# Attention with a mixture of experts: result rows written by token and choice, and scores of two head pairs on 32-row strips

### What is the reference?

```
xn = layernorm(x)
# attention: 16 heads of 16, window of 128 keys, blocks of 128 queries
scores = einsum('bhnqd,bhnkd->bhnqk', qb, kb) / sqrt(16); masked softmax; times v
mixed  = gate * local + (1 - gate) * remote;   attn = mixed @ out_w + out_b
# experts: 64 experts, hidden 128, each token takes 8 of them
tidx, tw = gate(xn)                      # 8 experts and their weights per token
y = sum over experts e of w_dense[:, e] * (silu(xn @ wg[e]) * (xn @ wu[e])) @ wdn[e]
shared = silu(xn @ Ws_gate) * (xn @ Ws_up) @ Ws_down
out = x + attn + y + shared
```

### What does the change do?

Each row in `slot_rows` grows from 256 to 272 words and carries its token's eight slot numbers and its place. In the expert stage VectorE finds from these, for each slot, which choice of the token it is (`keep_meta`), and GpSimd writes the result rows by indirect transfer straight to `home_rows`, ordered by token and choice (`send_home`); unused slots go to spare rows. In the second half SyncE reads a block's eight rows per token with one plain load; the 256 gathers are gone. Expert weights are now issued by SyncE, the loads of pairs by ScalarE. Four result buffers replace two.

The scores of pairs p and p+1 are issued alternately, each over only its own 32 rows of `qz` and `kT`; `qz` has a quarter of the elements, and both pairs wait until all earlier scores have been masked.

```diff
@@ SyncE, second half
+            def load_rows(j, t):
+                sp.dma_start(rows_in[:, j, :, :], home[t]).then_inc(rows_ready[j], 16)
...
@@ GpSimd: gathers and weight loads removed, this in their place
-                    pool.indirect_dma_start(rows_in[:, j, k, :], None, slot_outs,
-                                            bass.IndirectOffsetOnAxis(ap=idx_st[:, j, k:k + 1], axis=0)
-                                            ).then_inc(rows_ready[j], 16)
+            def send_home(j, u):
+                pool.wait_ge(y_kept, u + 1)
+                pool.sem_inc(blocks_begun, 1)
+                for a in range(2):
+                    pool.indirect_dma_start(home_rows, bass.IndirectOffsetOnAxis(ap=row_idx[:, j, a:a + 1], axis=0),
+                                            ys[j][:, a, :], None).then_inc(y_out[j], 16)
...
@@ TensorE, scores(i, p, nth), now called for even p only
                 if p >= 2 or nth:
-                    pe.wait_ge(masked, 2 * (n - 1))
-                heads = slice(p % PPC * 2, p % PPC * 2 + 2)
+                    pe.wait_ge(masked, 2 * n)
                 for u in range(2):
-                    last = mm(psS[:, p % 2, u * WIN:(u + 1) * WIN], qz[:, c, u, heads, :].rearrange("p h t -> p (h t)"),
-                              kT[:, c, u * UQ:u * UQ + WIN], start=True, stop=True)
-                last.then_inc(s_ready, 1)
+                    for m in (p, p + 1):
+                        r = slice(m % PPC * 2 * HD, (m % PPC + 1) * 2 * HD)
+                        last = mm(psS[:, m % 2, u * WIN:(u + 1) * WIN], qz[r, c, u, :, :].rearrange("p h t -> p (h t)"),
+                                  kT[r, c, u * UQ:u * UQ + WIN], start=True, stop=True)
+                        if u == 1:
+                            last.then_inc(s_ready, 1)
...
@@ ScalarE, expert stage
+            def load_pair(j, u):
+                act.dma_start(xs[j], slot_pairs[u]).then_inc(xs_in[j], 16)
...
+                if ahead and nth > 0:
+                    act.wait_ge(row_meta, u)
+                    load_pair((j + XS - 1) % XS, u + XS - 1)
...
@@ VectorE
-                v.tensor_tensor(qz[:, c, :, :, :], bcast(qT[:, c, :].rearrange("p (u t) -> p u t", u=2), HPC, 2),
-                                bcast(bcast(own_head[:], UQ, 2), 2, 1), ALU.mult).then_inc(q_kept, 1)
+                v.tensor_tensor(qz[:, c, :, :, :], bcast(qT[:, c, :].rearrange("p (u t) -> p u t", u=2), 2, 2),
+                                bcast(bcast(own_half[:], UQ, 2), 2, 1), ALU.mult).then_inc(q_kept, 1)
...
-                    if live:
+                    if live and s % 2 == 0:
                         mask_pair(i, s, nth)
+                        mask_pair(i, s + 1, nth)
...
+            def keep_meta(j, u, turn):
...
+                for a in range(2):
+                    last = v.scalar_tensor_tensor(nth_parts[:, a, :], xs[j][:, a, D:D + K], own_slot[:, j % 2, a:a + 1], nth_slot[:],
+                                                  ALU.is_equal, ALU.mult, accum_out=row_nth[:, a:a + 1])
+                last.then_inc(row_steps, 1)
+                v.tensor_scalar(own_slot[:, (j + 1) % 2, :], own_slot[:, j % 2, :], 2.0 * P, None, ALU.add)
+                dve.wait_ge(row_steps, 2 * u + 1)
+                v.tensor_tensor(nth_parts[:, :, 0], xs[j][:, :, D + K], row_nth[:], ALU.add).then_inc(row_steps, 1)
+                dve.wait_ge(row_steps, 2 * u + 2)
+                v.scalar_tensor_tensor(row_idx[:, j, :], nth_parts[:, :, 0], float(HOME), row_at[:, j, :], ALU.add, ALU.min).then_inc(row_meta, 1)
```

More of the change, by code:

```diff
@@ L40 @@
 PE_ROUND = 8
-XS, YS = 4, 2
+XS, YS = 4, 4
+ROW = 272
+META = K + 1
+HOME = T * K + 2 * YS * P
 NX = 4
@@ L52 @@
 MANY = 9
-ZROWS = 4
+ZROWS = 2
 TROWS = 8
@@ L98, in build @@
         own_head = sb("own_head", [P, HPC])
+        own_half = sb("own_half", [P, 2])
         rk_head = sb("rk_head", [P, LH])
@@ L121, in build @@
         top8 = sb("top8", [P, NB, K])
-        slot8 = sb("slot8", [P, NB, K])
+        meta = sb("meta", [P, NB, META])
+        slot8 = meta[:, :, 0:K]
+        row_at = sb("row_at", [P, YS, 2])
+        own_slot = sb("own_slot", [P, 2, 2])
+        nth_slot = sb("nth_slot", [P, K])
+        row_nth = sb("row_nth", [P, 2])
+        row_idx = sb("row_idx", [P, YS, 2], U32)
+        nth_parts = sb("nth_parts", [P, 2, K])
         slot_idx = sb("slot_idx", [P, NB, K], U32)
@@ L127, in build @@
         lat_rows = table(2).rearrange("p t e -> p (t e)")[:, 4 * P:8 * P]
-        tail_zeros = table(2).rearrange("p t e -> p (t e)")[:, 0:TROWS * D]
+        tail_zeros = shared_mem[:, 3 * NB * E - TROWS * ROW:3 * NB * E]
         tail_at = sb("tail_at", [P, EPD])
@@ L136, in build @@
         tile_no = sb("tile_no", [P, QT])
-        tile_cmp = sb("tile_cmp", [P, QT, E])
         tile_e = sb("tile_e", [P, QT])
@@ L142, in build @@
         ends_row = sb("ends_row", [1, E], I32)
-        x_out_st = sb("x_out_st", [P, 2, D])
+        x_out_st = sb("x_out_st", [P, 2, ROW])
         idx_st = sb("idx_st", [P, ROWS, K], U32)
@@ L146, in build @@
         qT = sb("qT", [P, DC, P])
-        qz = sb("qz", [P, DC, 2, HPC, UQ])
+        qz = sb("qz", [P, DC, 2, 2, UQ])
         kT = sb("kT", [P, DC, 2 * P])
@@ L185, in build @@
         rc_t = sm_mem[:].rearrange("p (t e) -> p t e", e=E)
+        tile_cmp = sm_mem[:, 0:QT * E].rearrange("p (q e) -> p q e", e=E)
         wv_in = pr_mem[:, 0:2 * D].rearrange("p (c n) -> p c n", c=DC)
@@ L188, in build @@
         gate_mul = pr_mem[:, 3 * D:5 * D]
-        xs = pr_mem[:, 0:XS * 2 * D].rearrange("p (j a d) -> p j a d", j=XS, a=2)
-        ys = sm_mem[:, 0:YS * 2 * D].rearrange("p (j a d) -> p j a d", j=YS, a=2)
-        xsT = sm_mem[:, YS * 2 * D:(YS + 2) * 2 * D].rearrange("p (j a c t) -> p j a c t", j=2, a=2, c=DC)
+        more_mem = sb("more_mem", [P, 2 * ROW + 4 * D])
+        xs = [m.rearrange("p (a d) -> p a d", a=2) for m in
+              [pr_mem[:, n * 2 * ROW:(n + 1) * 2 * ROW] for n in range(XS - 1)] + [more_mem[:, 0:2 * ROW]]]
+        ys = [m.rearrange("p (a d) -> p a d", a=2) for m in
+              [sm_mem[:, n * 2 * D:(n + 1) * 2 * D] for n in range(2)] +
+              [more_mem[:, 2 * ROW + n * 2 * D:2 * ROW + (n + 1) * 2 * D] for n in range(2)]]
+        xsT = sm_mem[:, 4 * D:8 * D].rearrange("p (j a c t) -> p j a c t", j=2, a=2, c=DC)
         sgT, hT = (prT_mem[:, n * 4 * P:(n + 1) * 4 * P].rearrange("p (j a t) -> p j a t", j=2, a=2)
@@ L312, in build @@
         weights_in = [sem(f"weights_in{j}") for j in range(2)]
+        row_meta = sem("row_meta")
+        row_steps = sem("row_steps")
         experts_ready = sem("experts_ready")
@@ L329, in build @@
         combined = sem("combined")
-        slot_rows = nc.dram_tensor("slot_rows", (SLOTS + E * P, D), F32, kind="Internal").ap()
-        slot_outs = nc.dram_tensor("slot_outs", (SLOTS, D), F32, kind="Internal").ap()
+        slot_rows = nc.dram_tensor("slot_rows", (SLOTS + E * P, ROW), F32, kind="Internal").ap()
+        home_rows = nc.dram_tensor("home_rows", (HOME, D), F32, kind="Internal").ap()
         xn_tiles = nc.dram_tensor("xn_tiles", (NB, P, D), F32, kind="Internal").ap()
         slot_pairs = slot_rows[0:SLOTS, :].rearrange("(u a p) d -> u p a d", a=2, p=P)
-        out_pairs = slot_outs.rearrange("(u a p) d -> u p a d", a=2, p=P)
+        home = home_rows[0:T * K, :].rearrange("(t p k) d -> t p k d", p=P, k=K)
         xt = A["L0_attn_x"].rearrange("b (t p) d -> p (b t) d", p=P)
@@ L393, in stage_scatter @@
                     sp.wait_ge(scattered[j], 16 * K * i)
-                sp.dma_start(x_out_st[:, j, :], xn_tiles[2 * i + j]).then_inc(scatter_in[j], 16)
+                sp.dma_start(x_out_st[:, j, 0:D], xn_tiles[2 * i + j]).then_inc(scatter_in[j], 16)
+                at = meta[:, bass.ds(2 * i + j, 1), :].rearrange("p a n -> p (a n)")
+                with nc.allow_non_contiguous_dma("9 words a row"):
+                    sp.dma_start(x_out_st[:, j, D:D + META], at).then_inc(scatter_in[j], 16)
             sp.wait_ge(slots_ready, 1)
@@ L406, in clear_unused @@
                 rows_of = slot_rows[bass.ds(total * P + n * (P * ZROWS), P * ZROWS), :]
-                sp.dma_start(rows_of.rearrange("(p r) d -> p (r d)", r=ZROWS), zeros).then_inc(cleared, 16)
+                sp.dma_start(rows_of.rearrange("(p r) d -> p (r d)", r=ZROWS), zeros[:, 0:ZROWS * ROW]).then_inc(cleared, 16)
             for e in range(RING):
@@ L411, in _ @@
                     stage_scatter(j, e + 1, False)
-                for n in range(2):
-                    clear_unused(2 * e + n)
+                for n in range(E // ZROWS // RING):
+                    clear_unused(E // ZROWS // RING * e + n)
                 sp.dma_start(ring_gu[:, e, :, 0:F], rows(A["L0_ffn_We_gate"][e])).then_inc(first_weights, 16)
@@ L421, in _ @@
                 sp.wait_ge(scattered[j], 16 * K * NB // 2)
[L424 to L446, removed]
@@ L447, in _, with load_expert @@
-            for j in range(YS):
```

(117 more changed lines are left out.)

### What does the profiler show before the change?

The page is one execution under the profiler, slowest core; times in us unless marked ns, Lnnn a source line. Parts: engine busy times, 40 slices in busy tenths (PEclk is TensorE's granted clock), DMA queues, the critical chain, the costliest instruction groups (busy, mean ns, idle before and its releaser), DMA issues.

```text
span 1354.2 us, 38388 instructions
## 1 busy us (share of the span) xinstructions
PE 1255.2 (93%) x9265; PEld 1164.4 (86%) x9267; DVE 845.9 (62%) x3412; ACT 902.5 (67%) x2383; POOL 711.0 (53%) x868
## 2 busy tenths in 40 slices
PE   3958999999999399999999999999999999999996
PEld 3947999999999298988989888888989898998985
DVE  6886666666666144444444444443358898989897
ACT  2316877777777266666666666666667777777774
POOL 6814777777777512222222222210057777777775
PEclk9978999999999699999999999999999999999998
DMA  8106455453333357777776767665523333333332
GB/s 251 63 32 257 161 196 193 157 194 115 111 111 107 115 176 213 217 218 224 218 210 214 214 216 220 210 185 161 164 90 109 106 111 105 110 107 112 109 109 86
DMA packets 151276, 212.47 MB, mean 157 GB/s; under 512 B 20929, under 2 KB 126146, under 8 KB 150210
## 3 DMA queue, kind: packets, MB, share of 16 engines
q1 hardware_dynamic: 117442, 114.41, 27.2%
q0 software_dynamic: 33792, 97.56, 22.7%
HBM read 111.24 MB, written 100.66 MB: 156 GB/s over the span
## 4 chain that ended last, share of the span: by engine, by line
PE 77%; DVE 12%; issue 6%; POOL 2%; DMA 1%; DVEq 1%; ACT 1%; SPq 0%; POOLq 0%; ACTq 0%
PE psS L960 22%; PE psS L833 10%; PE psT L944 5%; PE psO L969 5%; PE psM L969 5%; PE psT L847 4%; DVE x_all L1588 3%; PE psQ L780 2%; PE psV L791 2%; PE psQ L801 2%; PE psV L820 2%; PE psT L861 2%; PE psT L860 2%; PE psT L859 1%; PE psO L861 1%
## 5 line engine op out<-in xcount | busy, mean ns | idle before, releaser
L960 PEld LDWEIGHTS psS<-sm,wt 128*128 128x128 f32 x2560 | 299.4, 192 | 41.1 <-ACT sm L1220 37.7
L960 PE MATMUL psS<-sm,wt 128*128 128x128 f32 x2560 | 325.7, 281 | 3.7 <-ACT sm L1220 1.4
L658 POOL DMA_INDIRECT shared_mem<-slot_outs,idx_st x256 | 266.0, 1039 | 74.4 <-issue 67.0
L599 POOL DMA_INDIRECT slot_rows<-x_out_st,idx_st x256 | 256.1, 1000 | 77.4 <-issue 68.9
L1235 ACT COPY wt<-shared_mem 128x512 f32 x320 | 197.9, 619 | 105.3 <-issue 98.4
L1126 ACT ACTIVATE pr<-sm,nmax 128x192 f32<-128x192 f32 x512 | 205.1, 449 | 55.1 <-DVE nmax L1537 53.5
L833 PE MATMUL psS<-kT,qz 128*128 128x192 f32 x1024 | 225.2, 343 | 10.5 <-DVE qz L1480 8.3
L1614 DVE TENSOR_TENSOR prT<-psS,prT 128x256 f32<-128x256 f32 x160 | 67.9, 425 | 221.6 <-ACT prT L1226 221.6
L567 POOL DMA_DIRECT2D shared_mem<-in_L_ffn_We_gate x56 | 39.4, 704 | 313.1 <-PE psM L969 160.5
L833 PEld LDWEIGHTS psS<-kT,qz 128*128 128x128 f32 x1024 | 164.3, 192 | 18.1 <-issue 10.7
L1537 DVE CUSTOM_DVE_ANT_0 sm<-psS,pr 128x192 f32<-128x192 f32 x512 | 161.9, 353 | 22.2 <-issue 18.3
(11 more groups left out here) (266 smaller groups left out, 2363.3 us busy)
## 6 DMA issues: line engine op xcount, KB each, us to landing
pr<-slot_rows SPq DMA_DIRECT2D x160, 256.0 KB, 3.1
slot_outs<-sm SPq DMA_DIRECT2D x160, 256.0 KB, 2.4
slot_rows<-wt SPq DMA_DIRECT2D x16, 512.0 KB
shared_mem<-in_L_ffn_We_gate POOLq DMA_DIRECT2D x56, 128.0 KB, 3.6
shared_mem<-in_L_ffn_We_up POOLq DMA_DIRECT2D x56, 128.0 KB, 3.8
shared_mem<-in_L_ffn_We_down POOLq DMA_DIRECT2D x56, 128.0 KB, 3.8
x_all<-in_L_attn_x SPq DMA_DIRECT2D x4, 1024.0 KB, 9.3
xn_tiles<-sm SPq DMA_DIRECT2D x32, 128.0 KB, 1.9
```

The lines of the kernel that those rows point to most:

```text
L599: pool.indirect_dma_start(slot_rows, bass.IndirectOffsetOnAxis(ap=idx_st[:, j, k:k + 1], axis=0), x_out_st[:, j % 2, :], None).then_inc(sc ...
L658: pool.indirect_dma_start(rows_in[:, j, k, :], None, slot_outs, bass.IndirectOffsetOnAxis(ap=idx_st[:, j, k:k + 1], axis=0)).then_inc(rows ...
L960: last = mm(psS[:, j % 2, (2 * a + n) * P:(2 * a + n + 1) * P], wt[j % 2][:, a, c, n * F:(n + 1) * F], xsT[:, j % 2, a, c, :], start=(c == ...
```

### How long did it take before?

| what | value |
|---|---|
| median of three runs | 1353.65 us |
| profiled execution: time, span | 1355.72 us, 1354.2 us |
| TensorE busy, mean granted clock | 1255.2 us (93%), 0.98 |
| VectorE, ScalarE, GpSimd busy | 845.9, 902.5, 711.0 us |
| 120 to 300 us (first attention half): TensorE, VectorE, GpSimd busy | 178.5, 115.2, 137.0 of 180 us |
| 600 to 800 us (experts): TensorE, ScalarE, VectorE busy | 197.7, 135.9, 93.9 of 200 us |
| 1100 to 1300 us (second half): TensorE, VectorE, GpSimd busy | 193.7, 179.3, 158.0 of 200 us |
| one pair of scores in the chain that ended last | 4 matmul instructions, 0.73 us |
| one pair in the expert stage, in the same chain | gate and up 1.86 us (16 instructions), turn 0.44, down 0.87 |

### Did it help?

Run time went up by 2.1%.

The changed kernel took 1384.80 us (median of ten runs, 1371.98 to 1400.53) against 1353.51 us before: a ratio of 1.0213 with a 95% interval of 1.0182 to 1.0243. The ratio leaves out the three longest of the ten runs, which are slow ones; the median does not. The profiled execution has a span of 1388.2 us against 1354.2.

What follows compares the result with a forecast made beforehand. The prediction took the GpSimd scatter to bound the first half and TensorE the second half and expert stage, with ScalarE nearly full there; -3 - 34 + 6 + 3 = -28 us gave 1326 us, range 1296 to 1356.

Steps and rivals of the forecast that it cites:

- the strips overlap and shorten the scores: Second attention half: two pairs on different 32-row strips overlap, spacing falling from 0.183 to 0.116 us, saving 2.1 us a block.
- the second half so gains 34 us: Second attention half: with TensorE deciding, 16 blocks at -2.1 us each were booked as -34 us.
- two chains run level in the second half, the gathers and TensorE: Second half: gathers (147 in 200 us) and TensorE (busy 193.7 of 200) level; removing gathers leaves TensorE to decide.
- the way to the other side: Strongest case for slower (slower: 0.12): without strip overlap, the second half gains only some 8 us from freed GpSimd.
- the scatter binds the first half: First attention half: GpSimd's 256 back-to-back scatter transfers, not TensorE, set the end; shorter scores return only 3 us.
- ScalarE is nearly full in the expert stage, +6 us: Expert stage: ScalarE waits on products only 0.31 us a pair and now issues the loads, costing +6 us.
- The wait for the last transfer: After the expert stage: VectorE waits on the last result transfer, costing +3 us.
- The feared other side: Slower case (slower: 0.12): no strip overlap; loads cost ScalarE 0.2 us beyond slack, 160 times: +32 us, about 1378 us.

### Why was the prediction wrong?

The forecast was 1326 us: 28 us faster, almost all of it from shorter scores in the second attention half. The kernel became 2.1% slower, 1384.8 us. The main cause is TensorE's clock. With the scores on 32-row strips the granted clock of the second half fell from 1.00 to a mean of 0.88, and its scores, first to last, took 360.1 us instead of 337.2. At the full clock it would have taken about 317 us, and the kernel about 1342, less than before. Four added full-row matmuls a block brought the clock back to 0.99 and the kernel from 1384.8 to 1369.0 us, although they are 1.8 us of extra work in each block. The second half then took 340.4 us; 317 and the added work, less the wait that it filled, make 336. With three times the added work they make 388, and 390.5 was measured. So both measured times fit a clock's loss of 43 us.

That it takes the strips, and not the new order alone, was shown by changing one at a time. With two pairs together over all 128 rows the second half ran at 0.98; with strips one pair at a time the two halves ran at 0.88 and 0.92 (1480 us). Nor is it the new way of the result rows: with that part alone the second half ran at 0.99, and with the scores alone, in the old kernel, at 0.89.

Point by point:

- **That the strips overlap and shorten the scores: right, and more than forecast.** Eight instructions of two pairs went from 1.46 to 0.85 us at the full clock, 2.44 us a block of four such groups, against 2.1 forecast: 0.106 us an instruction, where the forecast took 0.116 from the 16 gate and up instructions in 1.86 us. The Trainium skill ("TensorE: Matmul & The Clock Gate", Part 3, The mechanism) has matmuls in distinct row groups overlap; these traces agree, with a factor of 1.7 for two.
- **That the second half so gains 34 us: wrong, and the step that failed.** It took durations at the full clock and held the clock fixed. At the full clock the stretch would have been about 317 us, a gain of 20; the lower clock took some 43 back. The Trainium skill ("TensorE: Matmul & The Clock Gate", Part 1, What's actually happening) says that the clock is set by how busy the array has lately been. The busy share that the profile shows does not separate the cases here: 95% both for the changed kernel's second half at 0.88 and for full rows in the same order at 0.98.
- **The order was put at nothing, and it is the second error.** With full rows, taking two pairs together costs 13 us in the first half and 15 in the second (340.8 against 327.6, 352.2 against 336.8), some 12 of the 15 at the full clock. Part of it are waits of TensorE: for ScalarE in a block's last step, 0.5 us in each of 15 blocks of either half (7.6 us; one pair at a time had none in the first half and 4.0 us in the second), and in the second half 6.0 us for an addition on VectorE, where one pair at a time waited 3.3 us for another of its results; the rest was not traced. These 12 us are the larger part of the gap between the 39 us that the overlap saves in a half (16 x 2.44) and the 20 that the full clock would have left. In whole kernels: the result rows alone took 1369.3 us, with the order of pairs added 1396.3, with the strips too 1384.8. So in this order the strips still save more than their lower clock costs, and undoing them alone would make the kernel slower.
- **That two chains run level in the second half, the gathers and TensorE: wrong.** The gathers ran back to back, but without them, and with the old scores, the second half took 336.8 us against 337.2. They kept pace; they did not set it. The 8 us that the way to the other side booked for the freed GpSimd are not there either.
- **That the scatter binds the first half: right.** The scores ended 10 us earlier there, the expert stage began 3.8 earlier (3 forecast).
- **That ScalarE is nearly full in the expert stage, +6 us: right.** The load's issue takes ScalarE's queue 0.39 us a pair; its wait for products fell from 19.1 to 1.3 us in 200, its queue entered the chain that ended last, and the stage took 8.2 us more. No run moved the issue of the loads back alone. The wait for the last transfer came to 3.7 us (3 forecast). These two are why the result rows alone cost 1.1% (1369.3 us): there they came to 8.6 and 4.4 us.
- **The feared other side was another.** It had strips that do not overlap and a loaded ScalarE at 1378 us; the time is near, the mechanism is not, so that it came close is luck.

What stays open: what about the strips makes the clock fall, and why the first half, with the same scores, kept 0.99 where the second fell to 0.88. The added matmuls also filled a wait of 0.52 us in front of the fall, so they do not tell whether the work or the end of the wait held the clock. That wait alone does not bring it down (full rows had it, at 0.98), and strips one pair at a time lost the clock without it. The second half has a few more short waits of TensorE for ScalarE (0.26 us each, two in a block); with the added matmuls they were still there, at 0.99, but no run took them away alone.

### What carries over to other kernels?

A shorter matmul is not all that a packed one changes: read the granted clock of the stage before and after, and when busy time does not fall although the matmuls got shorter, look for a half-speed stretch in the iterations. A cheap test is to add full-row work where the clock falls: if the kernel gets faster and the clock rises, the clock was the cause. And price a regrouping by itself, with the old arithmetic: here issuing two pairs together cost 27 us of the kernel's time before any strip was used.

### What did the runs show of the hardware?

- Two pairs of heads on different 32-row strips, alternating: eight fp32 instructions of 192 columns in 0.85 us, against 1.46 over 128 rows. One strip at a time, four took 0.84 us against 0.73, from the first start to the next matmul: a lone strip was slower than the full array.
- With the scores on strips the granted clock fell to 1.2 GHz for a part of 12 of 15 blocks (1154 to about 1160 us in the block shown, with 1.00 on both sides); executions of the changed kernel with a lower mean clock were longer: 1371.98 us at a mean of 0.958, 1392.08 at 0.931.
- Adding 1.81 us of full-row matmuls to the blocks of the changed kernel shortened its second half by 19.7 us, with the clock at 0.99 instead of 0.88.
- Strips one pair at a time lost the clock in a half (0.88) in which the profile shows TensorE waiting for another engine only at its start.
